# A four-layer graph network: the receiver-row selection of layer 3 on ScalarE or on VectorE

### What is the reference?

```python
x = x + L3(relu(layernorm(x)), edge_attr_32, src, dst)

# L3
msg_in = concatenate([h[src], h[dst], edge_features])            # 64 + 64 + 32
messages = silu(msg_in @ W1 + b1) @ W2 + b2                       # 64 units
att = softmax(silu(msg_in @ Wa1 + ba1) @ Wa2 + ba2, axis=0)       # over all edges
aggregated = segment_sum(messages * att, dst, N_NODES)
return silu(concatenate([h, aggregated]) @ Wu1 + bu1) @ Wu2 + bu2
```

### What does the change do?

In layer 3 alone, the stage `pick` moves from VectorE to ScalarE, where it is the last stage of a round. VectorE compared the receiver numbers with the node number of each partition in one operation. ScalarE has no comparison here: it takes the square of the difference of the two whole numbers, and then relu of one minus that square, which is one where they are equal and zero elsewhere. The second operation waits for the first by a new semaphore count. Layers 0 to 2 keep the comparison.

```diff
+                def pick(q, i):
+                    c[f"win_in{q}"].wait(act, 16 * loads * (i + 1))
+                    nc.scalar.activation(stack[q][0:WIN, :], dst_b[q], ACT.Square, scale=-1.0,
+                                         bias=base_col[:, bass.ds(i * SLOTS + q, 1)])\
+                        .then_inc(c["squared"].sem, 1)
+                    c["squared"].wait(act, g(q, i))
+                    nc.scalar.activation(stack[q][0:WIN, :], stack[q][0:WIN, :], ACT.Relu, scale=-1.0,
+                                         bias=ones_c[0:WIN, 0:1]).then_inc(c["pick_ready"].sem, 1)
...
-                    run(act, [(6, keep), (4, exp), (3, bias_max), (1, tanh)])
+                    run(act, [(6, keep), (4, exp), (3, bias_max), (1, tanh), (0, pick)])
...
-                    run(dve, [(5, weigh), (3, group_max), (2, silu), (1, add), (0, pick)], link)
+                    run(dve, [(5, weigh), (3, group_max), (2, silu), (1, add)], link)
```

More of the change, by code:

```diff
@@ L860, in _gnn @@
              "maxb_ready", "nmax_ready", "prob_ready", "comb_ready", "comb_out", "equal_ready", "index_ready",
-             "masked", "merge", "acc2_zeroed",
+             "masked", "merge", "acc2_zeroed", "squared",
              "vector_steps")
@@ L894, in edge_pass @@
             live |= {"tanh_ready", "max_ready", "maxT_ready", "max1_ready", "max_biased", "max_kept",
-                     "maxb_ready", "nmax_ready", "prob_ready", "merge", "acc2_zeroed"}
+                     "maxb_ready", "nmax_ready", "prob_ready", "merge", "acc2_zeroed", "squared"}
         for n, count in c.items():
```

### Where does the old version spend its time?

The page is one execution under the profiler, slowest core; times in us unless marked ns, Lnnn a source line. Parts: engine busy times, 40 slices in busy tenths (PEclk is TensorE's granted clock), DMA queues, the critical chain, the costliest instruction groups (busy, mean ns, idle before and its releaser), DMA issues. The chain is left out here.

```text
span 9661.1 us, 156297 instructions
## 1 busy us (share of the span) xinstructions
PE 6326.5 (65%) x30616; PEld 5567.7 (58%) x30616; DVE 4436.7 (46%) x11723; ACT 1470.1 (15%) x4210; POOL 7053.1 (73%) x6355
## 2 busy tenths in 40 slices
PE   6888888885555555555555555555557777777773
PEld 4777777764444444444444555555554666666661
DVE  3333333335444444444443322222222777777775
ACT  1111111111111111111112000000001333333330
POOL 4777777757888888888886677777772777777770
PEclk9999999995555555555555555555555555555555
DMA  4323333325555555555554111111111322322230
GB/s 138 82 82 82 82 82 83 82 62 85 80 79 80 80 79 80 80 80 80 79 80 81 40 41 41 41 41 41 41 41 47 82 82 82 83 82 82 82 82 10
DMA packets 1017433, 690.76 MB, mean 71 GB/s; under 512 B 708529, under 2 KB 811014, under 8 KB 1017358
## 3 DMA queue, kind: packets, MB, share of 16 engines
q0 software_dynamic: 376352, 309.49, 18.6%
q1 hardware_dynamic: 635664, 378.29, 15.0%
q10 hardware_dynamic: 5358, 2.33, 0.1%
HBM read 605.51 MB, written 84.56 MB: 71 GB/s over the span
## 5 line engine op out<-in xcount | busy, mean ns | idle before, releaser
L983 POOL DMA_INDIRECT work<-p_tab,idx x4704 | 4472.6, 951 | 1742.7 <-issue 1431.9
L1019 PE MATMUL bank<-rows,stack_all 64*128 64x128 f32 (+1 forms) x12544 | 3160.4, 430 | 2972.9 <-DVE stack_all L1141 2972.7
L1019 PEld LDWEIGHTS bank<-rows,stack_all 64*128 64x128 f32 (+1 forms) x12544 | 2786.0, 323 | 3278.6 <-DVE stack_all L1141 1704.6
L996 POOL DMA_INDIRECT sums<-acc,idx_e x1568 | 2481.6, 1583 | 574.8 <-issue 454.5
L1160 DVE TENSOR_TENSOR work<-work,bank 128x256 f32<-128x256 f32 (+1 forms) x1568 | 869.6, 555 | 2551.4 <-DMA work<-p_tab,idx 2539.3
L1033 PE MATMUL bank<-onehot,msg_all 128*128 128x32 f32 (+2 forms) x9408 | 1592.2, 333 | 21.4 <-DVE onehot L1224 8.8
L1033 PEld LDWEIGHTS bank<-onehot,msg_all 128*128 128x128 f32 (+2 forms) x9408 | 1434.5, 258 | 243.0 <-issue 187.5
L1084 ACT ACTIVATE msg_all<-work 128x256 f32<-128x256 f32 (+1 forms) x1176 | 574.4, 488 | 4995.2 <-DVE work L1160 4922.6
L1141 DVE TENSOR_SCALAR stack_all<-stack_all,base_col 32x512 f32<-32x512 f32 x1568 | 771.1, 492 | 208.0 <-issue 111.2
L1061 PE MATMUL bank<-msg_all,work 128*128 128x64 f32 x3136 | 771.4, 428 | 2.4 <-DVE work L1238 2.4
L1248 DVE TENSOR_TENSOR idx_e<-idx,dup 128x4 int32<-128x4 int32 x392 | 63.9, 163 | 1464.6 <-DMA sums<-acc,idx_e 1464.4
(11 more groups left out here) (140 smaller groups left out, 3195.4 us busy)
## 6 DMA issues: line engine op xcount, KB each, us to landing
stack_all<-dst_f SPq DMA_DIRECT2D x1568, 64.0 KB
acc<-in_src_cols SPq DMA_DIRECT2D x392, 256.0 KB
work<-p_tab,idx POOLq DMA_INDIRECT x4704
stack_all<-in_feat_cols SPq DMA_DIRECT2D x784, 64.0 KB
work<-in_edge SPq DMA_DIRECT2D x392, 128.0 KB
idx<-in_src_tiles SPq DMA_DIRECT2D x1568, 2.0 KB
sums<-acc,idx_e POOLq DMA_INDIRECT x1568
sums<-zero_row SPq DMA_DIRECT2D x8, 1600.0 KB, 7.8
```

Of the source, the lines that this page charges most:

```text
L983: pool.indirect_dma_start(z[q][:, j * hid:(j + 1) * hid], None, p_tab[layer], bass.IndirectOffsetOnAxis(ap=idx[q][:, j:j + 1], axis=0))\
L996: pool.indirect_dma_start(sums[q % 2 * SUB + j], bass.IndirectOffsetOnAxis(ap=idx_e[q][:, j:j + 1], axis=0), comb[q][:, j * D:(j + 1) * D] ...
L1019: mm = nc.tensor.matmul(bank[q % 2][:, j * hid:(j + 1) * hid], stack[q][0:depth, j * P:(j + 1) * P], rows[q][0:depth, 0:hid], start=True, ...
```

### What were the times without the change?

| | us |
|---|---|
| median of 3 runs | 9656.59 (9656.03 to 9657.64) |
| the profiled execution | 9662.93 |
| its span | 9661.1 |
| TensorE matmul busy | 6326.5 (65%) |
| VectorE busy | 4436.7 (46%) |
| ScalarE busy | 1470.1 (15%) |
| GpSimd busy | 7053.1 (73%) |

### What was predicted before the run?

GpSimd's gathers were taken to bound layer 3 at 5.00 us a group, about 1960 us for 392 groups; the new loop, 4.65 us plus three hand-offs, about 4.83 us, stayed under it, so 9658 us, range 9645 to 9725.

### What happened to the run time?

Change in run time: +0.59%.

| | before | after |
|---|---|---|
| median, us | 9657.11 (9656.03 to 9659.08, 4 runs) | 9712.36 (9711.78 to 9720.46, 4 runs) |
| ratio | | 1.0059, 95% interval 1.0042 to 1.0076 |
| the profiled execution, us | 9662.93 | 9711.78 |
| its span, us | 9661.1 | 9710.0 |
| VectorE busy, us | 4436.7 | 4272.7 |

The change made the kernel 55 us slower, and the interval lies above 1. The extra time lies in the edge pass of layer 3: from the start of its first gather to the start of its last addition the trace shows 1966.1 us before and 2022.0 us after.

The account below looks back on a forecast made before the run.

Parts of the forecast that it names:

- likeliest case: Whole kernel: the gathers stay the pace and the time stays within 0.2%, 9658 us; chance 0.65.
- the side that had 0.28: Whole kernel: slower by over 0.2%; chance 0.28.
- the gathers set the pace before: Layer 3's edge pass: GpSimd's gathers take 5.00 us a group, about 1960 us for 392 groups.
- ScalarE's busy time doesn't matter but its order does: Layer 3, ScalarE: free for most of the 5 us, but pick stands behind tanh, which waits for the addition.
- a closed loop from addition to addition: Layer 3: addition, tanh, two passes and pre close a loop of about 4.83 us, just under 4.99 us.
- the strongest rival: Layer 3: longer hand-offs and passes make the loop 5.25 us, 98 us more, 9755 us; slower by over 0.2% had 0.28.
- the size of that loop: Layer 3, addition to addition: 0.72 + 0.60 + 1.26 + 2.07 = 4.65 us, with hand-offs about 4.83 us.
- Two passes: ScalarE's square and relu over 32x512 in layer 3: 0.63 us each, 1.26 us together.
- The hand-offs from one step to the next: Layer 3's loop: three semaphore hand-offs at 0.06 us each, on top of the 4.65 us.
- whatever VectorE does: Layer 3: 392 groups take about 1960 us regardless of VectorE, if no other loop needs over 5.00 us.

### Why the prediction held in its range and missed in its likeliest case

The prediction put the time at 9658 us, within 0.2% of before, with a chance of 0.65; it came out at 9712 us, inside the range of 9645 to 9725, on the side that had 0.28.

**The main cause.** Before, the four gathers of a group set the pace of layer 3, 5.007 us a group. Moving the comparison to ScalarE, behind tanh, closed a chain from one addition to the next: addition, tanh, square, relu, product on TensorE, next addition. It took 5.155 us. The difference of 0.148 us in 391 steps from one addition to the next is 58 us. The trace of the whole pass has 56 us, as the kernel before took 5.40 and 6.72 us for its last two steps; the measured loss is 55 us. Three runs show the cause. With the two passes left in place but shortened by 0.09 us each, by taking away their operands of one number per partition, the kernel took 9665 us beside 9666 us before. With a third pass in the chain it lost 314 us, just the 55 us and a whole pass with its hand-off in each group, although ScalarE idles for some 2 us of every group. With the passes put ahead of tanh the addition waited for gathered rows again, and no longer for TensorE; 33 us of loss were left there for another reason, told below.

**What held.** That the gathers set the pace before, that ScalarE's busy time doesn't matter but its order does, and that a closed loop from addition to addition would decide: all as forecast. What came about was the strongest rival, a loop that is longer than the sum; it was taken to be 5.25 us and 9755 us, and it was 5.155 us and 9712 us. That the time fell into the range is in part luck: the rival's own figure lay 30 us outside it.

**The step that failed** is the size of that loop, 4.83 us in the prediction, and so its place under the 5.00 us of the gathers. It measured 5.155 us; the miss is 0.32 us, in two terms.
- Two passes were put at 0.63 us each, from layer 0's relu, which has the same number of columns but no bias tile. Both new passes take one number per partition from a tile, and took 0.72 us: 0.18 us more. Without that operand they took 0.63 us in this very place. The Trainium skill, "ScalarE: Activation LUTs", section "What ACT_TABLE_LOAD costs", states that each such pointer operand adds about 93 ns to an activation; the runs agree, with 0.717 and 0.721 us against 0.627 and 0.629 us.
- The hand-offs from one step to the next were put at 0.21 us together: three at 0.06 us, read off one between VectorE and TensorE, and 0.03 us inside the first step. The loop has five, and they took 0.36 us, 0.15 us more: from the addition's end to tanh 0.03 or 0.11 us, from relu's end to TensorE 0.05 to 0.23 us, from the product's end to the addition 0.04 or 0.15 us.

Without the first term the loop is level with the gathers, as the shortened passes showed. Without the second it would also stay under the gathers' 5.007 us, though no run tried that: in the few rounds outside the kernel's `Fori` loop the five hand-offs took 0.18 us, and a whole round with both long passes 4.98 us (see the last section). A margin of 0.17 us was set against a sum of five durations and five hand-offs, of which the two passes were read off an instruction of another form and the hand-offs off single gaps.

**What nobody forecast.** That the groups take as long "whatever VectorE does" was too broad. With the passes ahead of tanh the loop was gone and the kernel still lost 33 us (9699 us beside 9666 us). Without the 0.47 us comparison in VectorE's order, its multiplication of two SBUF tiles came to start 0.1 to 0.2 us ahead of the fourth gather in most groups, and that gather took 1.03 us in the mean in place of 0.946. A useless comparison on VectorE, which moved the multiplication away, brought the kernel to 9661 us, level with the kernel before on that chip. In the changed kernel itself this plays hardly a part: its gathers took 949 ns in the mean, and they wait for the loop.

### What carries over to other kernels?

Before work is moved to an engine with much idle time, write down what its new place waits for in program order, and see whether that closes a loop through other engines; if it does, sum the loop from rows of the same form of instruction (operands too), and read each hand-off between engines at every place of the `Fori` loop's body, not off one gap. A loop that comes as near to the pace as this one did is too close to call, and the cheap way out is to put the moved stage where nothing of its own group is awaited. Where GpSimd's gathers set the pace, check in the timeline what VectorE does as each gather starts: less work on an idle VectorE can move an operation on two SBUF tiles to just ahead of a gather's start.

### What did the runs show of the hardware that was not expected?

A gather that starts 0.05 to 0.26 us behind the start of VectorE's multiplication of two tiles in SBUF (0.425 us long) ends 1.245 us after that start, whatever its own: 258 such gathers in the kernel with the passes ahead of tanh, with a standard deviation of 0.002 us, and 30 in the kernel after, at 1.244 us. So the later it starts in that stretch, the less it loses: 1.165 us for the 17 in the kernel after that started 0.1 us behind, 1.053 us for those 0.2 us behind in the other kernel. One that starts 0.3 to 0.5 us behind took 0.945 us, one at the same time or sooner 0.947 us, against 0.946 us in the kernel before. The Trainium skill, "SBUF — State Buffer", section "Who interferes with whom", states that a VectorE instruction with two SBUF inputs contends with a GpSimd instruction that reads SBUF, and that whichever issues first goes ahead. The traces agree with who waits for whom: a gather that had started wasn't lengthened, and the multiplication then took 0.457 us in place of 0.425 (123 of them, with the passes ahead of tanh). Of DMAs that GpSimd issues the same section infers that an operation of this form (`tensor_tensor`) doesn't hold them up; these gathers, which read their indices from SBUF, were held up.

The same chain of the same instructions ran at two speeds. The kernel writes out the first three turns of four groups of the edge pass, and its last stages, as straight code, and runs the turns between in a `Fori` loop on the chip. In the straight code early in layer 3 of the kernel after, a round took 4.98 us. This is its timeline: start us, duration us, operation, idle before.

```profile
7492.78 0.69 DVE L1169 TENSOR_TENSOR work<-work,bank 128x512 f32<-128x512 f32 x1 [0.81 <-PE bank L1019]
...
7493.50 0.60 ACT L1089 ACTIVATE bank<-work 128x512 f32<-128x512 f32 x1 [2.06 <-DVE work L1169]
...
7494.13 0.72 ACT L1115 ACTIVATE stack_all<-stack_all,base_col 32x512 f32<-32x512 f32 x1
...
7494.88 0.72 ACT L1119 ACTIVATE stack_all<-stack_all,ones_c 32x512 f32<-32x512 f32 x1
...
7495.65 2.07 PE L1019 MATMUL bank<-rows,stack_all 64*128 64x128 f32 x8 [1.08 <-ACT stack_all L1119]
...
7497.76 0.69 DVE L1169 TENSOR_TENSOR work<-work,bank 128x512 f32<-128x512 f32 x1 [0.81 <-PE bank L1019]
```

All durations are those of the later rounds, and the granted TensorE clock is 0.5, the lower of its two levels (1.2 GHz), in both stretches. Only the hand-offs differ: from addition to tanh 0.03 us here and 0.11 us in three of four rounds there, from relu to TensorE 0.05 us here and up to 0.23 us there, from product to addition 0.04 us here and up to 0.15 us there. Which it is goes by the place in the code. Of the ten steps between additions in the straight code at the start, eight took 4.98 us and the other two waited for gathered rows; the last step of the pass, behind the `Fori` loop, took 4.98 us again, with the gathers some 12 us ahead. The 380 steps between repeat 5.13, 5.06, 5.08 and 5.34 us, by the place of the group in the loop's turn. The kernel with a third pass shows the same, 5.64 us outside and 5.72 to 6.00 us inside. What in the `Fori` loop makes a hand-off longer wasn't tried and stays open.
